# Scores first, then maxima, and the mask of a bank one step later, in an attention and mixture-of-experts kernel

## What was changed

In each step `score_unit` is called ahead of `max_bank`. `mask_bank` is called for the bank of the step before, which `owed` names, so that the mask of step k, and with k odd the semaphore that releases VectorE's reduction, is issued in step k + 1 behind the maxima of that step.

```diff
             ATTEND_AT = (4, 5, 7, 9)
 
+            def owed(b, g, k):
+
+                if k:
+                    return b, g, k - 1
+                return (b, g - 1, EB - 1) if g else (b.plus(-1), QUADS - 1, EB - 1)
+
             def step(b):
...
                         small(b, g, k)
-                        if mb.exists:
-                            max_bank(mb, mg, k)
                         if b.exists:
                             score_unit(b, g, k)
                         if mb.exists:
-                            mask_bank(mb, mg, k)
+                            max_bank(mb, mg, k)
+                        owed_b, owed_g, owed_k = owed(mb, mg, k)
+                        if owed_b.exists:
+                            mask_bank(owed_b, owed_g, owed_k)
                         if pb.exists and k in ATTEND_AT:
                             attend(pb, pg, ATTEND_AT.index(k))
```

## The program it belongs to

```python
Q = (hidden_states @ Wq.T).reshape(b, t, h, d)
latent_k = hidden_states @ Wk_down.T
latent_v = hidden_states @ Wv_down.T
q_lat = jnp.einsum('bthd,hdl->bthl', Q, q_to_latent)
logits = jnp.einsum('bthl,bsl->bhts', q_lat, latent_k) / math.sqrt(l)
logits = jnp.where(causal[None, None], logits, jnp.float32(-1e+30))
attn = jax.nn.softmax(logits, axis=-1)
ctx_lat = jnp.einsum('bhts,bsl->bhtl', attn, latent_v)
heads = jnp.einsum('bhtl,hld->bthd', ctx_lat, v_up)
out = heads.reshape(b, t, h * d) @ Wout.T
...
x = _layernorm(x + attention(x))
x = _layernorm(x + ffn(x))      # top 2 of 8 experts, silu(x w1) * (x w3) @ w2
```

## The kernel as it stood

| | |
|---|---|
| median of 3 runs | 1315.2 us |
| the profiled execution | 1311.75 us, span 1309.9 us |
| TensorE matmuls busy | 882.1 us (67%) |
| VectorE busy | 722.7 us (55%) |
| ScalarE busy | 595.5 us (45%) |
| GpSimd busy | 532.2 us (41%) |
| mean granted TensorE clock | 0.828 of full speed |

### Its profile

One profiled execution on the slowest core, in us unless ns is written; L12 is line 12 of the kernel. 1 busy time (PEld: TensorE's weight loads), 2 busy tenths in 40 slices (PEclk: granted clock), 3 DMA queues, 4 the chain that ended last, 5 costly groups with the idle time before them and its releaser, 6 DMA issues. The chain is left out here.

```text
span 1309.9 us, 25846 instructions
## 1 busy us (share of the span) xinstructions
PE 882.1 (67%) x7455; PEld 449.5 (34%) x7456; DVE 722.7 (55%) x1753; ACT 595.5 (45%) x1355; POOL 532.2 (41%) x690
## 2 busy tenths in 40 slices
PE   2447758658585685847758568588814999999910
PEld 1223314224242332423324233242212666656600
DVE  1455546657565485755758557574233455545554
ACT  1105536446363463635536355365402555545536
POOL 3103223425344253533425344345533555555561
PEclk9858779789787797977879788787756999999955
DMA  3222142333333234233342333422246422222286
GB/s 72 48 67 67 32 94 65 95 91 78 92 87 82 75 76 104 67 89 86 77 98 70 89 98 70 96 58 51 57 127 159 123 74 75 72 72 72 69 214 173
DMA packets 128124, 113.32 MB, mean 87 GB/s; under 512 B 23308, under 2 KB 113934, under 8 KB 124961
## 3 DMA queue, kind: packets, MB, share of 16 engines
q1 hardware_dynamic: 119584, 95.16, 30.0%
q0 software_dynamic: 8448, 16.93, 3.9%
HBM read 67.51 MB, written 44.25 MB: 85 GB/s over the span
## 5 line engine op out<-in xcount | busy, mean ns | idle before, releaser
L730 ACT ACTIVATE probs<-score 128x512 f32<-128x512 f32 x640 | 363.6, 599 | 430.2 <-PE score L544 426.7
L867 DVE TENSOR_REDUCE part_max<-maxs 128x8 f32<-128x1024 f32 x320 | 388.2, 1218 | 189.6 <-PE maxs L596 185.4
L569 PE MATMUL maxs<-k_stack,q_stack 48*128 48x512 bf16 (+3 forms) x1024 | 230.5, 330 | 226.2 <-DVE part_max L867 168.1
L476 POOL TENSOR_SCALAR_AFFINE_SELECT probs<-probs 128x512 f32<-128x512 f32 (+1 forms) x320 | 175.0, 547 | 484.6 <-ACT probs L730 481.7
L544 PE MATMUL score<-q_stack,k_stack 51*128 51x512 bf16 (+3 forms) x1024 | 257.2, 323 | 17.7 <-ACT probs L730 9.4
L621 PE MATMUL attn<-probs,v_aug 128*32 128x512 f32 (+3 forms) x2048 | 226.9, 520 | 4.2 <-DVE heads_out L881 2.1
L569 PEld LDWEIGHTS maxs<-k_stack,q_stack 48*128 48x128 bf16 x1024 | 74.4, 98 | 406.4 <-DVE part_max L867 221.9
L1127 POOL DMA_INDIRECT expert_results<-res,res_to x136 | 133.6, 982 | 125.7 <-DVE res_to L1256 86.2
L594 PE MATMUL maxs<-ahead,rows_of 64*128 64x256 bf16 (+1 forms) x640 | 161.7, 273 | 0.0
L494 POOL DMA_INDIRECT expert_rows<-image,row_i x128 | 127.3, 994 | 45.4 <-issue 30.5
L1163 PE MATMUL psH<-probs,rowsT 128*128 x272 | 142.4, 605 | 4.8 <-ACT rowsT L1207 4.4
(11 more groups left out here) (152 smaller groups left out, 1047.7 us busy)
## 6 DMA issues: line engine op xcount, KB each, us to landing
rows<-expert_rows SPq DMA_DIRECT2D x136, 65.0 KB
ya<-expert_results SPq DMA_DIRECT2D x32, 256.0 KB, 5.4
parts_q<-q_parts SPq DMA_DIRECT2D x48, 128.0 KB, 2.4
parts_k<-k_parts SPq DMA_DIRECT2D x48, 128.0 KB, 3.1
q_stack<-parts_q SPq DMA_DIRECT2D x32, 192.0 KB
k_stack<-parts_k SPq DMA_DIRECT2D x32, 192.0 KB
heads<-heads_out SPq DMA_DIRECT2D x64, 72.0 KB
x_in<-_attn_hidden_states_dram SPq DMA_DIRECT2D x16, 256.0 KB, 3.3
```

Of the source, the lines that this page charges most:

```text
L476: pool.affine_select(out=blocks, in_=blocks, compare_op=ALU.is_ge, fill=0.0, base=0, pattern=pattern, channel_multiplier=-1).then_inc(s_tr ...
L569: pe.matmul(bank[:, c0:c0 + P * (i + 1)], qs[lo:lo + MAX_ROW, HP * g + pr, P * i:P * i + P], ks[lo:lo + MAX_ROW, HP * g + pr, 0:P * (i + 1 ...
L730: act.activation(probs[:, g % 2, k, :], score[:, k % 2], ACT.Exp).then_inc(s_exp, 1)
L867: dve.tensor_reduce(part_max[:, kind, :, at:at + 4], maxs[:, (g * MB + m) % 2].rearrange("p c (i t) -> p c i t", t=P), AX.X, ALU.max)\
```

## Forecast, written ahead of the run

VectorE, some nine tenths busy in 33 us of each batch, was taken as what must be kept fed. Delays of 2.8, 2.5 and 1.2 us made 6.5 us a batch, 91 us over 14, on 1315: 1405 us, range 1330 to 1450.

## Measured

Change in run time: +14.1%.

With the change the kernel takes 1500.2 us (median of 4 runs, 1486.59 to 1511.59) against 1311.1 us for the kernel before: a ratio of 1.141, with a 95% interval of 1.130 to 1.152. It is slower by 14%. The forecast was 1405 us, in a range up to 1450 us.

What follows compares the result with a forecast made beforehand.

Steps and rivals of the forecast that it cites:

- VectorE must be kept fed in the 33 us behind the DMA round trip, and the round trip itself stays: Attention loop, 52.9 us a batch: round trip unchanged; in the other 33 us VectorE is some nine tenths busy.
- Reductions can no longer follow each other, because the mask stands behind the next maxima, which wait for the reduction before: Between reductions in the 33 us: links of 0.55 us each, about five uncovered, 2.8 us a batch.
- The mask stands behind the attention matmuls of its step: Odd step k = 5 on TensorE: three delays of 0.85 us, 2.5 us a batch.
- It stands behind the small products where one comes: At k = 9, with a projection in the next step: three delays of about 0.4 us, 1.2 us a batch.
- The delays add up: In the 33 us of each batch: 2.8, 2.5 and 1.2 us summed to 6.5 us, 91 us over 14 batches.
- TensorE's own work stays as it was: TensorE in the attention loop: its own work unchanged since row halves still alternate; no cost counted.
- Row halves of the array still take turns: TensorE's products in the attention loop: row halves still alternate, so its own work stays as it was; no cost counted.
- The way named for a faster kernel: Attention loop: scores run ahead, links hide under VectorE's work; 1.5 us a batch won, 1294 us; chance 0.07 (faster by over 1%).

## Looking back

### Why the prediction was wrong

The direction was right, the size was not: 1405 us was forecast, with at most 1450, and 1500.2 us measured. The loss forecast was 6.5 us a batch; the batches became longer by 10.7 us, from 51.7 to 62.3 us between the reciprocals of which VectorE makes one a batch.

**The main cause.** The mask of an odd step releases VectorE's reduction, and the change puts it one step late, behind whatever TensorE does in between. With only the masks of even steps late the kernel took 1311.3 us (ratio 1.001); with all masks late and the scores not in front, 1534.0 us (1.173); with the scores in front and no mask late, 1310.1 us (1.001). So the late mask of the odd step is the whole loss. What makes it dear is what TensorE does between the maxima of the odd step and their mask: the attention matmuls of that step, and the small products and the score of the next. With the late mask ahead of the next maxima, which takes their wait out, the kernel took 1467.5 us (1.123). From there, putting the small products behind the mask as well gave 1372.9 us (1.049), and taking the attention matmuls out of its way instead gave 1376.2 us (1.050). Each of the two gives back about 7 points while the other is there, so neither is the main part by itself.

**How it comes about.** Some of the small products wait for work that VectorE does behind earlier reductions. In the change, TensorE waits for `k_rest` (what VectorE leaves of the keys for the next of their bf16 parts, before the buffer `misc` can be written again), and VectorE then waits for TensorE. The timeline of both engines there, in the kernel after:

```profile
711.37 1.21 DVE L874 TENSOR_REDUCE part_max<-maxs 128x8 f32<-128x1024 f32 x1
712.51 0.67 DVE L893 TENSOR_TENSOR k_rest<-misc,k_parts 128x512 f32<-128x512 f32 x1
...
713.23 1.23 PE L649 MATMUL misc<-wvT,xT 128*128 128x128 f32 x8 [1.95 <-DVE k_rest L893]
...
714.39 0.61 PE L569 MATMUL maxs<-k_stack,q_stack 48*128 48x512 bf16 x1
...
715.00 0.31 PE L596 MATMUL maxs<-ahead,rows_of 64*128 64x128 bf16 x1
...
715.35 1.22 DVE L874 TENSOR_REDUCE part_max<-maxs 128x8 f32<-128x1024 f32 x1 [2.17 <-PE maxs L596]
```

And in the kernel before:

```profile
654.62 0.68 DVE L886 TENSOR_TENSOR k_rest<-misc,k_parts 128x512 f32<-128x512 f32 x1
...
654.75 0.22 PE L596 MATMUL maxs<-ahead,rows_of 64*128 64x128 bf16 x1
...
655.22 1.21 DVE L867 TENSOR_REDUCE part_max<-maxs 128x8 f32<-128x1024 f32 x1
655.36 1.16 PE L649 MATMUL misc<-wvT,xT 128*128 128x128 f32 x8
...
656.45 0.39 PE L569 MATMUL maxs<-k_stack,q_stack 48*128 48x512 bf16 x1
```

Before, the next reduction's mask was already out (654.75), and VectorE reduced (655.22) while TensorE ran the projection (655.36). After, TensorE stands still for 1.95 us until `k_rest` is made, and VectorE for 2.17 us until projection, score, maxima and mask are through. At this place the engines take turns where they worked side by side. The Trainium skill (PSUM — Partial Sum Buffer, section "Engine vs sequencer instructions") says that VectorE's queue is strictly in order and that matmuls start and complete in program order. The trace agrees: the mask's matmul at 715.00 us comes behind the projection at 713.23 us, though nothing links the two but their order.

Standing still is not all of it. Over seven batches, from the fifth reciprocal to the twelfth, with the same 2723 rows of TensorE, first before and then after (length, busy time and count of each engine, granted clock, DMA share, GB/s):

```profile
399.98:787.50 387.52, 264.37 (x2723) 125.14 (x2723) 243.01 (x505) 188.92 (x371) 160.18 (x224) 0.84 0.35 85
466.17:936.93 470.76, 354.25 (x2723) 149.67 (x2723) 241.73 (x504) 191.95 (x371) 159.67 (x224) 0.68 0.28 70
```

The seven batches became 83.2 us longer, and TensorE was busy for 89.9 us more. It stood still for 116.5 us in all, against 123.2 us before: the standing still moved from behind the round trip into the stretch where VectorE needs its masks (in one batch of each kernel, from 5.3 to 11.2 us in that stretch), and the same products took longer at the lower clock. How much of the loss comes from the new places of the pauses, and how much from the lower clock that goes with them, no run separates.

**Step by step.**

- *VectorE must be kept fed in the 33 us behind the DMA round trip, and the round trip itself stays.* Right: in one batch of each kernel the round trip took 19.1 us (19.9 before), and the rest 50.5 us (32.9 before), with 27 us of VectorE work in it either way. VectorE was put at some nine tenths busy in the 33 us behind the round trip; its busy time there was 27.05 of 32.92 us, 82%, so a little more slack was left than was counted.
- *Reductions can no longer follow each other, because the mask stands behind the next maxima, which wait for the reduction before.* This was put as the first mechanism, with 2.8 us a batch, 39 us over 14 batches. It is real (0.50 us between reductions that had been back to back) and its size was about right: with the mask ahead of the maxima's wait the kernel took 1467.5 us instead of 1500.2, a gain of about 2 points, though the intervals of the two ratios (up to 1.129, and from 1.130) nearly touch.
- *The mask stands behind the attention matmuls of its step.* Forecast at 2.5 us a batch, 35 us in all, for step 5; those of step 7 had no term. With the odd mask behind the attention matmuls alone, and nothing else of the change but the scores in front, the kernel took 1351.8 us, 40 us over the kernel before. With the small products ahead of the mask as well, the same matmuls cost 91 us (1467.5 against 1376.2).
- *It stands behind the small products where one comes.* This is the step that failed first: forecast as three delays of 0.4 us in step 9, the attention matmuls of that step included, 1.2 us a batch or 17 us in all. With the small products and the score ahead of the mask and the attention matmuls out of its way, the kernel took 1376.2 us, 64 us over the kernel before; with the attention matmuls there too, putting the small products ahead of the mask took it from 1372.9 to 1467.5 us, 95 us. The sum left out places: five of a batch's nine small products come in even steps, ahead of the mask of an odd one, and only two of these follow a step 9. And I had counted the time that they take and not the waits for VectorE in front of them: in 600 us of the trace these came to 17.5 us for the projection behind `k_rest` and 14.8 us for the transpose behind `row_max`, 1.6 to 1.9 us a batch each. A third wait, 13.5 us, is in front of the output projection, which comes in an odd step and stands ahead of that step's mask in both kernels.
- *The delays add up.* They do not, and this failed too: 2.8 points for the attention matmuls alone, 5.0 for small products and score without them, 12.3 for both. Why is not shown. Slack that the first delay uses up is one explanation. The other is the clock: from 300 to 900 us it was 0.81 and 0.82 with one of the two in the mask's way, and 0.71 with both. The prediction's own arithmetic is off by 1 us (1315 + 91 is 1406), which changes nothing.
- *TensorE's own work stays as it was.* This was put at nothing and failed as well. Its products stayed, their time didn't: 1058.0 us busy against 882.1. From 625 to 658 us of the trace before, the granted clock was 0.90, in the same part of a batch after it was 0.67, and an attention group of eight matmuls with 512 columns that took 1.07 us at the higher level took 1.93 us at the lower. The Trainium skill (TensorE: Matmul & The Clock Gate, section "HAM oscillation — how this bites in real kernels") describes matmul bursts between waits that fall back to the low clock. The trace agrees in part: behind 1.95 us of standing still the projection ran nearly as fast as before (1.23 us against 1.16), and only the maxima behind it ran at the lower level (0.61 us for 512 columns, 0.39 us at the higher). How much of the 189 us the clock makes by itself wasn't settled: extra matmuls in the pauses brought it from 0.69 to 0.76 and the time stayed at 1499.3 us, but they took 60 us of 600 themselves.
- *Row halves of the array still take turns.* True, and without worth here: with the scores in front and each mask right behind its maxima, products in a row fall into the same half, TensorE was busy for 434.8 instead of 420.1 us of 600, and the kernel took 1310.1 us against 1309.5.

The way named for a faster kernel, scores that run ahead while the maxima wait, gave nothing by itself (1.001).

### What to carry to other kernels

When an instruction that releases another engine is moved back, count everything between its old and its new place, and above all the waits of that work: where an item itself waits for the released engine, the two engines take turns at that place. Don't add up such delays one by one: measure them together. Delay what releases nobody freely (the masks of the even steps cost nothing), and leave the releasing one where it is. A busy share doesn't show such a loss: TensorE's rose from 67% to 71% while the kernel became 14% slower. What showed it was VectorE's idle time ahead of its reductions, by what ended it (189.6 to 445.1 us), and the granted clock beside TensorE's busy time for the same number of products.

### What the runs showed that was not expected

- Two delays on the same round trip between engines cost more together (12.3 points) than the sum of each alone (2.8 and 5.0). The granted clock stayed at 0.81 and 0.82 with either and fell to 0.71 with both.
- The same products took TensorE 176 us more (1058.0 - 882.1), nearly the whole 183 us by which the span grew. With pauses of 1.5 to 2 us spread over the batch went a granted clock of 0.69 instead of 0.84 from 300 to 900 us, although TensorE's busy share rose and it stood still no longer in all. The Trainium skill (Perfetto Trace Analysis, section "Identifying the Most-Contended Engine") calls the share of busy matmul time no good measure of how near TensorE is to its limit, and the trace agrees: the share rose from 67% to 71% for the same products.
- Whether products alternate between the halves of the array, and which of scores and maxima come first, made no difference to the time that can be measured (one run changed both, ratio 1.001).
